# Last expert stage: slots held as TensorE's stationary side, gate and up weights streamed, and the gated values turned back

**Profiler page.** The page is one execution under the profiler, slowest core; times in us unless marked ns, Lnnn a source line. Parts: engine busy times, 40 slices in busy tenths (PEclk is TensorE's granted clock), DMA queues, the critical chain, the costliest instruction groups (busy, mean ns, idle before and its releaser), DMA issues.

```text
span 1206.5 us, 20994 instructions
## 1 busy us (share of the span) xinstructions
PE 1078.2 (89%) x7516; PEld 922.7 (76%) x7516; DVE 574.1 (48%) x1778; ACT 413.3 (34%) x985; POOL 221.9 (18%) x202
## 2 busy tenths in 40 slices
PE   9999898989989999877889999767768998999995
PEld 9999476675789899856789999555557778888884
DVE  8998562643654200558652001466764346322223
ACT  1001463544633333248324444165631110222220
POOL 2000030000015200435130002255531010300004
PEclk9999899999998999977879999866659998999998
DMA  6000010000019899300058997100002000877772
GB/s 190 1 1 1 1 36 1 35 0 18 1 36 324 304 329 320 113 0 2 1 195 299 319 317 244 27 1 1 1 1 70 1 1 11 282 264 249 262 272 78
DMA packets 40999, 139.04 MB, mean 115 GB/s; under 512 B 9482, under 2 KB 24074, under 8 KB 29924
## 3 DMA queue, kind: packets, MB, share of 16 engines
q1 hardware_dynamic: 31744, 124.28, 29.3%
q0 software_dynamic: 9184, 13.83, 4.0%
HBM read 125.42 MB, written 12.61 MB: 114 GB/s over the span
## 4 chain that ended last, share of the span: by engine, by line
PE 72%; DVE 14%; issue 4%; POOL 3%; ACT 3%; DMA 2%; POOLq 0%; DVEq 0%; SPq 0%; ACTq 0%
PE PS L944 16%; PE PS L965 12%; PE PS L718 8%; PE PS L682 6%; PE PS L732 6%; PE PS L659 5%; PE PS L667 5%; PE PS L708 3%; POOL VS L563 3%; PE PS L800 2%; DVE WA L1470 2%; PE PS L892 1%; PE PS L854 1%; DMA slot_results<-row_space 1%; PE PS L652 1%
## 5 line engine op out<-in xcount | busy, mean ns | idle before, releaser
L944 PE MATMUL PS<-XB,WA 128*128 128x128 f32 (+1 forms) x1904 | 236.8, 283 | 3.3 <-ACT XB L1235 1.3
L944 PEld LDWEIGHTS PS<-XB,WA 128*128 128x128 f32 (+1 forms) x1904 | 227.9, 190 | 14.8 <-issue 8.0
L965 PE MATMUL PS<-WB,HT 128*128 128x256 f32 x748 | 173.6, 382 | 1.9 <-DVE row_space L1796 1.9
L965 PEld LDWEIGHTS PS<-WB,HT 128*128 128x128 f32 x748 | 136.7, 190 | 23.7 <-issue 7.9
L718 PE MATMUL PS<-ident,WB 125*125 125x125 f32 x600 | 117.4, 337 | 41.8 <-DVE WA L1470 28.4
L718 PEld LDWEIGHTS PS<-ident,WB 125*125 125x125 f32 x600 | 94.5, 231 | 66.1 <-issue 60.5
L1250 ACT ACTIVATE HT<-PS,WA 128x128 f32<-128x128 f32 x272 | 85.0, 364 | 147.0 <-PE PS L944 147.0
L1796 DVE COPY row_space<-PS 128x256 f32<-128x256 f32 x45 | 19.1, 424 | 229.2 <-PE PS L965 229.0
L667 PE MATMUL PS<-ident 128*128 128x128 f32 x880 | 114.5, 294 | 5.0 <-POOL ident L490 2.2
L667 PEld LDWEIGHTS PS<-ident 128*128 128x128 f32 x880 | 112.0, 210 | 6.1 <-POOL ident L490 2.2
L1160 ACT ACTIVATE WB<-WB,nmx 125x625 f32<-125x625 f32 x120 | 97.5, 812 | 54.7 <-PE PS L718 30.6
(11 more groups left out here) (330 smaller groups left out, 1251.1 us busy)
## 6 DMA issues: line engine op xcount, KB each, us to landing
WB<-in_l_w SPq DMA_DIRECT2D x34, 1024.0 KB
WA<-in_l_w SPq DMA_DIRECT2D x17, 1364.0 KB, 6.0
WA<-in_l_w SPq DMA_DIRECT2D x17, 1030.0 KB, 5.1
WA<-in_l_w SPq DMA_DIRECT2D x17, 1028.0 KB, 6.2
WB<-in_l_w SPq DMA_DIRECT2D x17, 640.0 KB
slot_results<-row_space SPq DMA_DIRECT2D x45, 128.0 KB, 5.5
row_space<-slot_rows SPq DMA_DIRECT2D x42, 128.0 KB, 2.1
slot_rows<-KT SPq DMA_DIRECT2D x1, 2176.0 KB, 21.6
```

The source lines that it names most:

```text
L944: last = pe.matmul(HB[j % 2][0:w, k * SLOTS:(k + 1) * SLOTS], WA[s][:, f * n1 + at:f * n1 + at + w], XB[:, s, f, :], start=(f == 0), stop= ...
L965: last = pe.matmul(YB[:, 0:D], HT[0:w, m, 0:SLOTS], WB[s][0:w, m * D:(m + 1) * D], start=(m == 0), stop=(m == len(hid) - 1))
```

**Starting point.**

| what | value |
|---|---|
| median of 3 runs (lowest, highest) | 1208.86 us (1208.28, 1209.62) |
| profiled execution: its time; its span | 1208.7 us; 1206.5 us |
| TensorE busy in the span (weight loads) | 89% (76%) |
| VectorE, ScalarE busy | 48%, 34% |
| last expert stage, 1060 to 1180 us: TensorE busy | 100% |
| the same stretch: VectorE; ScalarE | 22 to 25%; 21 to 24% |
| the same stretch: granted TensorE clock; DMA | 1.00; 237 to 271 GB/s |
| share of the chain that ended last: first product, second product (all three stages) | 16%, 12% |

**Reference program.**

```python
def _L3_ffn_ref(x, router_w, w1, w2, w3):
    ...
    probs = jax.nn.softmax(logits, axis=-1)
    topk_probs, topk_idx = jax.lax.top_k(probs, TOP_K)
    topk_probs = topk_probs / (jnp.sum(topk_probs, axis=-1, keepdims=True) + 1e-09)
    onehot = jax.nn.one_hot(topk_idx, N_EXPERTS, dtype=flat.dtype)
    gates = jnp.einsum('nk,nke->ne', topk_probs, onehot)
    h1 = jnp.einsum('nc,ehc->neh', flat, w1)
    h3 = jnp.einsum('nc,ehc->neh', flat, w3)
    h = jax.nn.silu(h1) * h3
    y = jnp.einsum('neh,ech->nec', h, w2)
    out = jnp.einsum('ne,nec->nc', gates, y)
```

**Patch.** In the last stage the sides of the first product are exchanged. TensorE holds the slots (`XB`) and streams gate and up columns of `WA` together, in three parts of 256, 256 and 170 hidden units (512, 512 and 340 streamed columns). Silu and product then work on tiles of 128 slots by up to 256 units, into `HS`, which is the unused part of `HT` behind its slots. Each part is turned by two TensorE transposes into PSUM (`HST`); ScalarE copies parts 0 and 2 from there into `HT`, VectorE part 1. The turns stand between the parts, and the last one inside the second product. The second product is the same as before. The small product `late_slots` of block 2 moves behind its second product, and a semaphore (`info_read`) guards the PSUM bank that it shares with `HST`.

```diff
-        JOBS = {"l0": 4, "l1": 4, "l3": 6}
+        JOBS = {"l0": 4, "l1": 4, "l3": 3}
...
+        GATE3 = [256, 256, 682 - 512]
+        HS = [HT[:, j, SLOTS:SLOTS + w] for j, w in enumerate(GATE3)]
+        HST = [PS[:, min(3 + j, 4), 256:512].rearrange("p (m n) -> p m n", n=SLOTS) for j in range(3)]
...
+                def gated(b, c, j):
+                    s = c % 2
+                    if c >= 1 or j >= 2:
+                        pe.wait_ge(hidden, jobs * b + (jbase if j == 0 else jbase + j - 1))
+                    w = GATE3[j]
+                    both = WA[s][:, 0:2 * KC * n1].rearrange("p (k f n) -> p k f n", k=2, f=KC)
+                    for f in range(KC):
+                        last = pe.matmul(HB[j % 2][:, 0:2 * w].rearrange("p (k n) -> p k n", k=2), XB[:, s, f, :],
+                                         both[:, :, f, j * 256:j * 256 + w], start=(f == 0), stop=(f == KC - 1))
+                    last.then_inc(hid_ready, 1)
+
+                def turn_hidden(b, j):
+                    pe.wait_ge(hidden, jobs * b + (jbase + j + 1))
+                    if j == 0 and isinstance(b, int) and b > LATE:
+                        pe.wait_ge(y_parts, 2 * q + b - LATE)
+                    elif j == 0 and not (isinstance(b, int) and b == 0):
+                        pe.wait_ge(y_copied, b + LATE * q)
+                    elif j == 1 and not (isinstance(b, int) and b < 3):
+                        pe.wait_ge(info_read, 1)
+                    for m in range(2):
+                        w = min(128, GATE3[j] - m * 128)
+                        last = pe.transpose(HST[j][0:w, m, :], HS[j][:, m * 128:m * 128 + w], ident[:, :])
+                    last.then_inc(hidden_turned, 1)
...
+                    if name == "l3":
+                        gated(b, c, 0)
+                        gated(b, c, 1)
+                        turn_hidden(b, 0)
+                        gated(b, c, 2)
+                        turn_hidden(b, 1)
+                    for j in range(jobs if name != "l3" else 0):
...
                     for m, w in enumerate(hid):
-                        if name == "l3" or m % 2 == 0:
-                            job = m if name == "l3" else m // 2
-                            pe.wait_ge(hidden, jobs * b + (jbase + job + 1))
+                        if name == "l3":
+                            if m == 2:
+                                pe.wait_ge(turned_copied_v, b + 1)
+                                turn_hidden(b, 2)
+                            elif m % 2 == 0:
+                                pe.wait_ge(turned_copied_a, 2 * b + m // 4 + 1)
+                        elif m % 2 == 0:
+                            pe.wait_ge(hidden, jobs * b + (jbase + m // 2 + 1))
...
+                    def copy_turned(j):
+                        act.wait_ge(hidden_turned, 3 * b + j + 1)
+                        for m in range(2):
+                            w = min(128, GATE3[j] - m * 128)
+                            last = act.activation(HT[0:w, 2 * j + m, 0:SLOTS], HST[j][0:w, m, :], ACT.Copy)
+                        last.then_inc(turned_copied_a, 1)
+
                     for j in range(jobs):
+                        if name == "l3" and j == 2:
+                            copy_turned(0)
                         act.wait_ge(hid_ready, jobs * b + (jbase + j + 1))
...
-                            w = HID3[j]
-                            act.activation(SG[0:w, j % 2, 0:SLOTS], HB[j % 2][0:w, 0:SLOTS], ACT.Silu)\
-                               .then_inc(gate_done, 1)
+                            w = GATE3[j]
+                            act.activation(SG[:, j % 2, 0:w], HB[j % 2][:, 0:w], ACT.Silu).then_inc(gate_done, 1)
+                            if j == 2:
+                                copy_turned(2)
...
                         for j in range(jobs):
-                            w = HID3[j]
+                            if j == 2:
+                                dve.wait_ge(hidden_turned, 3 * b + 2)
+                                v.tensor_copy(HT[:, 2:4, 0:SLOTS], HST[1]).then_inc(turned_copied_v, 1)
+                            w = GATE3[j]
                             dve.wait_ge(gate_done, jobs * b + (j + 1))
-                            v.tensor_tensor(HT[0:w, j, 0:SLOTS], HB[j % 2][0:w, SLOTS:2 * SLOTS],
-                                            SG[0:w, j % 2, 0:SLOTS], ALU.mult).then_inc(hidden, 1)
+                            v.tensor_tensor(HS[j], HB[j % 2][:, w:2 * w], SG[:, j % 2, 0:w], ALU.mult)\
+                             .then_inc(hidden, 1)
```

More of the change, by code:

```diff
@@ L346, in graph_network @@
         info_ready = sem("info_ready")
+        info_read = sem("info_read")
         selected = sem("selected")
@@ L356, in graph_network @@
         gate_done = sem("gate_done")
+        hidden_turned = sem("hidden_turned")
+        turned_copied_a = sem("turned_copied_a")
+        turned_copied_v = sem("turned_copied_v")
         hidden = sem("hidden")
@@ L934, in block_of_tokens @@
                     pe.wait_ge(xb_done, B + 1)
-                    for j in range(jobs):
+                    if name == "l3":
[5 more added lines that the diff above has]
+                    for j in range(jobs if name != "l3" else 0):
                         if c >= 1 or j >= 2:
@@ L938, in block_of_tokens @@
                         for k in range(2):
[L939 to L942, removed]
+                            at = (2 * j + k) * 128
                             for f in range(KC):
-                                last = pe.matmul(HB[j % 2][0:w, k * SLOTS:(k + 1) * SLOTS],
-                                                 WA[s][:, f * n1 + at:f * n1 + at + w], XB[:, s, f, :],
+                                last = pe.matmul(HB[j % 2][:, k * SLOTS:(k + 1) * SLOTS],
+                                                 WA[s][:, f * n1 + at:f * n1 + at + 128], XB[:, s, f, :],
                                                  start=(f == 0), stop=(f == KC - 1))
@@ L954, in block_of_tokens @@
                         turn_rows(c + 1, i)
-                    if c == 2:
+                    if c == 2 and name != "l3":
                         late_slots()
@@ L967, in block_of_tokens @@
                     last.then_inc(yb_ready, 1)
+                    if c == 2 and name == "l3":
+                        late_slots()
                     if last_block:
@@ L1242, in block_of_tokens @@
                             if c >= 1 or j >= 2:
-                                act.wait_ge(hidden, jobs * b + (jbase + j - 1))
-                            w = HID3[j]
-                            act.activation(SG[0:w, j % 2, 0:SLOTS], HB[j % 2][0:w, 0:SLOTS], ACT.Silu)\
-                               .then_inc(gate_done, 1)
+                                act.wait_ge(hidden, jobs * b + (jbase if j == 0 else jbase + j - 1))
+                            w = GATE3[j]
+                            act.activation(SG[:, j % 2, 0:w], HB[j % 2][:, 0:w], ACT.Silu).then_inc(gate_done, 1)
+                            if j == 2:
+                                copy_turned(2)
                         else:
@@ L1740, in late_weights @@
                     own.wait()
+                    if name == "l3":
+                        v.engine_nop().then_inc(info_read, 1)
                     own.step(v.tensor_tensor(
```

**Outcome.** Run time went down by 0.83%.

The changed kernel takes 1198.32 us (median; 1197.37 to 1199.22) where the kernel before, timed beside it, takes 1208.57 us: a ratio of 0.9917, 95% interval 0.9902 to 0.9932, so 8.2 to 11.8 us faster.

A forecast was written before the change was run, and what follows sets the result against it. TensorE alone was taken to bound the last expert stage: 1.1 to 1.2 us saved less 0.81 us of transposes a block, over 17 blocks -5.1 to -7.0 us, half a microsecond taken off, giving 1203.3 us (1199.5 to 1207.2).

The forecast's parts named there:

- The new first product: Last expert stage: 8 matmuls of 512 and 4 of 340 columns take 4.65 to 4.75 us, 1.1 to 1.2 less.
- The waits: Last stage: the way through ScalarE and VectorE, at most 1.43 us, fits behind TensorE work; third transpose pair tightest.
- The feared outcome: Third-pair wait and ScalarE copy miss by 0.5 to 0.6 us, each block 0.2 us longer, about 1212 us; slower 0.10.
- the added transposes at 0.135 us each: Last stage, TensorE: six added transposes per block cost 0.81 us.
- -0.3 to -0.4: Net change per last-stage block in us: first-product saving less six added transposes.
- The correction for the first blocks: Half a microsecond in all taken off the gain, as first blocks have no row transposes to hide the wait.
- Seventeen blocks were counted: Last stage: the net block gain was counted over 17 blocks, -5.1 to -7.0 us.
- 5.5 forecast: Whole gain in us: -5.1 to -7.0 over 17 blocks, with half a microsecond taken off; predicted time 1203.3 us.
- 48 matmuls of 0.122 us: Old last-stage block: first-product matmuls take 5.87 us of 9.02, with no idle time on TensorE between them.

**Why the prediction had the direction right and the size wrong.**

The main cause of the gain: TensorE sets the pace of the first 15 blocks of the last expert stage, and it needs 8.44 us instead of 9.02 us for a middle block. Together with the second block, which lost a standstill, that is 9.03 of the 9.1 us between the two profiled spans. Most of the 0.58 us a block, 0.46 us, were late starts in the old layout, which it lost without the exchange too, in two steps that are told below; the exchange itself is worth the other 0.12 us.

**The new first product was priced rightly.** The forecast gave 4.65 to 4.75 us for the streams of 512 and 340 columns; they take 4.70 us, 1.17 us less than before.

**The waits hid, as forecast, but for one block.** The feared outcome was that the way through ScalarE and VectorE would miss TensorE's work by half a microsecond in each block. No gap shows in a middle block. When the transposes were issued twice, the block grew by 0.66 us, just their own time, so it is TensorE work that sets it. Only in the second block does the third pair of transposes come about 0.15 us late.

**The term that failed: the added transposes at 0.135 us each.** That price was taken from the old kernel's pair of row turns, 0.27 us from their start to that of the next matmul. But that pair stood behind the 42-wide weight piece, and its weights were loaded late: with that piece made 128 wide in the old layout, the same pair took 0.21 us. In the changed kernel six transposes take 0.64 us, not 0.81, and the row turn itself fell from 0.27 to 0.22 us, for which the forecast had no term. Both make 0.22 us a block: -0.58 us where -0.3 to -0.4 was forecast, about 2.8 us over the twelve middle blocks.

**The correction for the first blocks had the wrong sign.** Half a microsecond was taken off for them, which left some 0.6 us for three blocks. They gained 2.0 us: 1.26 us in the second block, which went from 9.66 to 8.40 us, 0.5 us in the third and 0.3 us in the first (there the same code differs by more than that from trace to trace). The second block's 0.69 us standstill before the third job was in the trace of before, and the longer parts cover it. Of the wait that the half microsecond stood for, 0.15 us shows, in the second block.

**Seventeen blocks were counted, fifteen arrive.** After the fifteenth block the chain of waits goes through its store and ten gathers on GpSimd, 35 us to the end in either kernel. With the transposes doubled in the last two blocks only, TensorE's last scatter came 1.30 us later and the end 0.24 us, in one execution. This error went the other way, about 0.7 us.

Together: 5.5 forecast, + 2.8 for transposes and row turns, + 1.4 for the first blocks, - 0.7 for the last two, is 9.0 us, what the 15 blocks show. The medians differ by 10.25 us; the interval of 8.2 to 11.8 us holds both, and what the other 1.2 us are no trace shows.

**What the 5.87 us of the old first product consisted of was not seen.** The forecast read it as 48 matmuls of 0.122 us with TensorE never waiting. In fact 0.46 us of the old block was late starts, 0.41 us of it in the first product. With the old layout and a third PSUM bank for its six jobs, nothing else that bears on a middle block, the block fell from 9.02 to 8.82 us: 0.20 us were jobs waiting for their bank. With the last weight piece 128 wide as well (its last 42 hidden units replaced by others, the same number of matmuls), it fell to 8.56 us: 0.26 us were late weight loads. That the new streams would have no such late starts was assumed and not argued; in a middle block of the changed kernel they have none, at 0.43 us from one 512-column record to the next and 0.29 us for 340 columns, but for 0.10 us at the first.

What the exchange does on top is small: its streams save 0.76 us (5.46 to 4.70), the transposes cost 0.64 us, net 0.12 us a block. Of the 0.76 us, 0.57 us are columns no longer streamed: with its last part widened by 688 columns in all, the exchanged layout needs 9.01 us a block. The other 0.2 us comes with 12 long records in place of 48 short ones: with as many columns as the old layout, 6144 a block, the widened streams take 5.26 us, where the old layout without its late starts takes 5.46 us. Length is needed for the whole: streamed in pieces of at most 128 columns, each with its own load of the slots, the exchanged layout needs 9.17 us a block, more than the kernel before.

On the late loads the Trainium skill (TensorE: Matmul & The Clock Gate, section "Step-by-step: what each phase is for") says that TensorE takes a weight load ahead of matmuls still in flight if row groups do not conflict or the load goes to the background buffer. The traces here agree between pieces of one width, where the row turn's load begins 0.11 us before its matmul (1076.62 and 1076.73 us, all pieces 128 wide). At a change from a 42-wide to a 128-wide matmul piece it was not ahead; why not is not shown here.

**What to carry to other kernels.**

A row without idle time can still hold waits: compare the time of a run of matmuls with its count times the spacing of undisturbed ones, and look for late weight loads, before a layout is exchanged. Here a third bank and an even piece width brought 7.25 of the 9.03 us without any exchange, in a kernel whose last 42 hidden units were replaced by others; whether a padding that keeps the result costs more was not tried. The changed kernel still has such a place: the last piece of its second product is 42 rows high, and its load comes late in every block,

```profile
1077.32 0.30 PEld L1007 LDWEIGHTS PS<-WB,HT 42*128 42x128 f32 x2 [0.33 <-issue]
```

The second product ends with three starts of 0.31 to 0.32 us, where the others of 256 columns are 0.22 us apart: 0.29 us a block, untried.

Price an added operation from a place where it is not the first behind a change, and count only the blocks that lie before the point where the chain of waits leaves the engine.

**What the runs showed of the hardware that was not expected.**

- With a fresh 128-wide weight load for each, f32 matmul records of 42 columns cost nearly as much as those of 128: 16 records, half of each width, take 1.71 us (0.107 us each), 32 of 128 columns 3.68 us (0.115 us each). A narrow moving side saves next to nothing, while from 340 to 512 columns each is paid for (four records, 1.15 to 1.72 us).
- A 42-wide piece among 128-wide ones in the stationary side of matmuls costs more than a wide one: 0.26 us a block less when it was made 128 wide. The 42-wide transpose of the changed kernel shows no such delay (the pair that holds it takes 0.22 us, the others 0.21).
- A transpose of 128 x 128 f32 values takes 0.11 us of TensorE, one record, about half of an f32 matmul of as many columns (two records, 2 x 5.46/48 = 0.23 us).
